# Attention and mixture-of-experts block on eight cores: one score bank per head, and several instructions moved

### Which function is being tuned?

```python
x = x + conv_ref(ln(x))                  # x: (8, 16, 16, 96)
t = t + moe(ln(t))                       # t: the 256 tokens of an image
# conv_ref, per image (8 heads of 12 channels, windows of 4x4 tokens):
xc = mean of x over each window          # 16 windows
attn = softmax(qc kc^T * scale); idx = top 4 windows of each window and head
xo = attn @ vc
yo = fine attention of each token to the tokens of its 4 chosen windows
z = 0.5 * dwconv3x3(upsample(xo)) + 0.5 * yo
out = dwconv3x3(z) @ pw_w.T + pw_b
# moe: gate, best 2 of 4 experts, gelu(t @ w1 + b1) @ w2 + b2, weighted sum
```

### Which lines change?

Each head's first and second scores share one bank, so `lower` of the third pair no longer waits for exponentials, and pair 2's `scores_a` comes after pair 0's `lower`. The replication matmuls write bank 0 and stand ahead of the last `scores_b`. Three DVE memsets move behind the maxima. The row means of `pw` move ahead of ACT's `stacked(0)`, and POOL makes the tap weights before `xo_diag`. PE's head becomes transpose, both poolings, transpose, then one filler of 2 blocks (256 columns) where there were one of 1 block and one of 4. The later banks are renumbered to fit.

```diff
--- before.py
+++ after.py
@@ -184,12 +184,12 @@
 
         XT, POOLED, COARSE, VPROJ = (4, 5), 1, 6, 7
         KQ, STACK = (2, 3), (4, 5, 2, 3)
-        SCORE_A, SCORE_B, PV = (0, 1, 4, 5, 2, 3, 6, 7), (0, 1, 4, 5, 0, 1, 2, 3), (7, 4)
+        SCORES, REPLICA, PV = (0, 1, 4, 5, 2, 3, 6, 7), 0, (1, 4)
         VC_AT, SC_AT = TOK, 2 * NWIN
-        CONV, ZMAP = (0, 1), (COARSE, 3)
-        XT2, GATE, UP = (6, 7), 0, (2, 3, 4, 5)
-
-        Y = [(0, 0), (1, 1), (6, 6), (7, UP[0])]
+        CONV, ZMAP = (6, 7), (2, 3)
+        XT2, GATE, UP = (0, 1), 6, (2, 3, 4, 5)
+
+        Y = [(6, 6), (7, 7), (0, 0), (1, UP[0])]
         WARM_FIRST, WARM_LATER = 7, 5
 
         x_in = [sem(f"x_in_{c}") for c in range(CHUNKS)]
@@ -293,10 +293,6 @@
                 nc.gpsimd.tensor_scalar(x_mid[:, c, 0:C], xs[:, c, :], mean_var[:, c, 0:1], None, ALU.subtract).then_inc(x_centred, 1)
             nc.gpsimd.tensor_copy(x_mid[:, :, AT_MEAN:COLS], mean_var[:, :, 0:1]).then_inc(x_columns, 1)
 
-            pool.wait_ge(xo_scaled, 1)
-            pool.wait_ge(ind_in, 16)
-            nc.gpsimd.tensor_tensor(xo_diag[:, :, :], xo_own[:, :, :], own_head.unsqueeze(2).to_broadcast([P, HEADS, D]),
-                                    ALU.mult).then_inc(xo_done, 1)
             pool.wait_ge(small_in, 16)
             pool.wait_ge(pw_mean_done, 1)
             nc.gpsimd.tensor_scalar(pw_mid[:, 0:C], pw_sb, pw_mid[:, AT_MEAN:COLS], None, ALU.subtract).then_inc(pw_centred, 1)
@@ -305,6 +301,10 @@
             for n, k in enumerate(PE_TAPS):
                 nc.gpsimd.tensor_scalar(tap_w[:, n, :], pw_mid[0:C, :], small_sb[0:C, S_DW + k:S_DW + k + 1], None,
                                         ALU.mult).then_inc(taps_ready, 1)
+            pool.wait_ge(xo_scaled, 1)
+            pool.wait_ge(ind_in, 16)
+            nc.gpsimd.tensor_tensor(xo_diag[:, :, :], xo_own[:, :, :], own_head.unsqueeze(2).to_broadcast([P, HEADS, D]),
+                                    ALU.mult).then_inc(xo_done, 1)
 
             pool.wait_ge(w1_in, 16)
             for e in range(EXPERTS):
@@ -353,7 +353,7 @@
 
             def exp_chunks(h, some):
                 act.wait_ge(b_psum, h + 1)
-                scores = bank(SCORE_B[h]).rearrange("p (c q) -> p c q", c=CHUNKS)
+                scores = bank(SCORES[h]).rearrange("p (c q) -> p c q", c=CHUNKS)
                 nc.scalar.activation(probs[:, h, some, :], scores[:, some, :], ACT.Exp, scale=SCALE).then_inc(exp_done, 1)
 
             def exps(h):
@@ -365,6 +365,8 @@
             act.wait_ge(top_neg_done, 1)
             nc.scalar.activation(ec[:, :], bank(COARSE)[:, SC_AT:SC_AT + NWIN], ACT.Exp, bias=top_neg[:, 0:1], scale=COARSE_SCALE,
                                  accum_out=ec_sum[:, 0:1]).then_inc(ec_done, 1)
+            act.wait_ge(small_in, 16)
+            nc.scalar.activation(pw_part[:, :], pw_sb, ACT.Copy, scale=1.0 / C, accum_out=pw_mid[:, AT_MEAN:COLS]).then_inc(pw_mean_done, 1)
             stacked(0)
             stacked(1)
 
@@ -374,8 +376,6 @@
             act.wait_ge(xo_psum, 1)
             nc.scalar.activation(xo_own[:, :, :].rearrange("p h d -> p (h d)"), bank(COARSE)[:, 0:C], ACT.Identity,
                                  scale=ec_rec[:, 0:1]).then_inc(xo_scaled, 1)
-            act.wait_ge(small_in, 16)
-            nc.scalar.activation(pw_part[:, :], pw_sb, ACT.Copy, scale=1.0 / C, accum_out=pw_mid[:, AT_MEAN:COLS]).then_inc(pw_mean_done, 1)
             for h in range(HEADS - 2):
                 exps(h)
 
@@ -494,24 +494,24 @@
             nc.vector.tensor_copy(ecT[:, :], bank(COARSE)[0:NWIN, 0:P]).then_inc(ecT_done, 1)
             dve.wait_ge(ec_done, 1)
             nc.vector.reciprocal(ec_rec[:, :], ec_sum[:, :]).then_inc(ec_rec_done, 1)
+
+            def maxima(h, heads):
+                dve.wait_ge(a_psum, h + heads)
+                some = ps[:, SCORES[h]:SCORES[h] + heads, :].rearrange("p b (c k) -> p (b c) k", c=CHUNKS)
+                nc.vector.tensor_reduce(row_max[:, h:h + heads, :].rearrange("p h c -> p (h c)"), some, AX.X, ALU.max).then_inc(a_max, heads)
+
+            for t in range(PAIRS):
+                maxima(2 * t, 2)
             nc.vector.memset(z_mid[:, :, :], 0.0).then_inc(z_zero, 1)
             nc.vector.memset(z_left[:, :, :], 0.0).then_inc(z_zero, 1)
             nc.vector.memset(g_prob[:, :, :], -1.0).then_inc(g_set, 1)
 
-            def maxima(h, heads):
-                dve.wait_ge(a_psum, h + heads)
-                some = ps[:, SCORE_A[h]:SCORE_A[h] + heads, :].rearrange("p b (c k) -> p (b c) k", c=CHUNKS)
-                nc.vector.tensor_reduce(row_max[:, h:h + heads, :].rearrange("p h c -> p (h c)"), some, AX.X, ALU.max).then_inc(a_max, heads)
-
-            for t in range(PAIRS):
-                maxima(2 * t, 2)
-
             dve.wait_ge(rep_psum, 1)
             dve.wait_ge(upc_in, 16)
             dve.wait_ge(upb_in, 16)
-            nc.vector.tensor_tensor(up_a[:, :], bank(COARSE)[:, 0:C], upc_sb[:, U_W:U_W + C], ALU.mult).then_inc(up_a_done, 1)
+            nc.vector.tensor_tensor(up_a[:, :], bank(REPLICA)[:, 0:C], upc_sb[:, U_W:U_W + C], ALU.mult).then_inc(up_a_done, 1)
             rows = slice(0, TAPS_B * NWIN)
-            nc.vector.tensor_tensor(upb_sb[rows, B_W:B_W + C], bank(COARSE)[rows, P:P + C], upb_sb[rows, B_W:B_W + C],
+            nc.vector.tensor_tensor(upb_sb[rows, B_W:B_W + C], bank(REPLICA)[rows, P:P + C], upb_sb[rows, B_W:B_W + C],
                                     ALU.mult).then_inc(up_a_done, 1)
 
 
@@ -654,12 +654,11 @@
                 pe.wait_ge(xn_done, c + 1)
                 nc.tensor.transpose(bank(XT[c])[0:C, 0:P], xn[:, c, :], ident[:, :]).then_inc(xt_psum, 1)
 
+            turn_chunk(0)
             pool_chunk(0)
-            turn_chunk(0)
-            keep_warm(WARM_TURN, WARM_FIRST, 1)
+            pool_chunk(1)
             turn_chunk(1)
-            pool_chunk(1)
-            keep_warm(WARM_HEAD, WARM_FIRST)
+            keep_warm(WARM_HEAD, WARM_FIRST, 2)
 
             def project(g, w, tok, first=False):
                 for i, n in enumerate((1, 0)):
@@ -712,7 +711,7 @@
                 for c in range(CHUNKS):
                     for h in (2 * t, 2 * t + 1):
                         rows, _ = head_rows(h)
-                        ins = nc.tensor.matmul(bank(SCORE_A[h])[:, TOK * c:TOK * c + TOK], kq_st[rows, t, 1, P * c:P * c + P],
+                        ins = nc.tensor.matmul(bank(SCORES[h])[:, TOK * c:TOK * c + TOK], kq_st[rows, t, 1, P * c:P * c + P],
                                                kq_st[rows, t, 0, :], start=True, stop=True)
                         if c == CHUNKS - 1:
                             ins.then_inc(a_psum, 1)
@@ -722,7 +721,7 @@
                 for c in range(CHUNKS):
                     for h in (2 * t, 2 * t + 1):
                         at = HALF * ((h + 1 - own) % 2)
-                        dst = bank(SCORE_B[h]).rearrange("p (c q) -> p c q", c=CHUNKS)
+                        dst = bank(SCORES[h]).rearrange("p (c q) -> p c q", c=CHUNKS)
                         ins = nc.tensor.matmul(dst[:, :, P * c + at:P * c + at + HALF], row_max[at:at + HALF, h, c:c + 1].to_broadcast([HALF, P]),
                                                neg_ident[at:at + HALF, at:at + HALF].unsqueeze(1).to_broadcast([HALF, CHUNKS, HALF]),
                                                start=(c == 0 and not own), stop=False, skip_group_check=True)
@@ -736,7 +735,7 @@
                 for c in range(CHUNKS):
                     for h in (2 * t, 2 * t + 1):
                         rows, _ = head_rows(h)
-                        ins = nc.tensor.matmul(bank(SCORE_B[h])[:, TOK * c:TOK * c + TOK], kq_st[rows, t, 0, P * c:P * c + P],
+                        ins = nc.tensor.matmul(bank(SCORES[h])[:, TOK * c:TOK * c + TOK], kq_st[rows, t, 0, P * c:P * c + P],
                                                kq_st[rows, t, 1, :], start=False, stop=True, skip_group_check=True)
                         if c == CHUNKS - 1:
                             ins.then_inc(b_psum, 1)
@@ -769,11 +768,11 @@
             pe.wait_ge(ecT_done, 1)
             pe.wait_ge(vc_done, 1)
             nc.tensor.matmul(bank(COARSE)[:, 0:C], ecT[:, :], vc[:, :], start=True, stop=True).then_inc(xo_psum, 1)
-            pe.wait_ge(kq_ready, PAIRS)
-            scores_a(2)
             pe.wait_ge(neg_ready, 1)
             pe.wait_ge(a_max, 2)
             lower(0, 0)
+            pe.wait_ge(kq_ready, PAIRS)
+            scores_a(2)
             scores_b(0)
             pe.wait_ge(a_max, 4)
             lower(1, 0)
@@ -782,18 +781,18 @@
             scores_a(3)
             scores_b(1)
             pe.wait_ge(a_max, 6)
-            pe.wait_ge(exp_done, 2)
             lower(2, 0)
             scores_b(2)
             pe.wait_ge(a_max, HEADS)
             lower(3, 0)
-            scores_b(3)
             pe.wait_ge(xo_done, 1)
             pe.wait_ge(upc_in, 16)
+            pe.wait_ge(exp_done, 1)
```

(5 more changed lines are left out.)

### What does the profiler show before the change?

The page is one execution under the profiler, slowest core; times in us unless marked ns, Lnnn a source line. Parts: engine busy times, 40 slices in busy tenths (PEclk is TensorE's granted clock), DMA queues, the critical chain, the costliest instruction groups (busy, mean ns, idle before and its releaser), DMA issues.

```text
span 40.5 us, 897 instructions; the slowest of 8 cores (39.8 to 40.5 us)
## 1 busy us (share of the span) xinstructions
PE 36.9 (91%) x306; PEld 30.0 (74%) x306; DVE 25.3 (62%) x98; ACT 20.7 (51%) x55; POOL 18.5 (46%) x37
## 2 busy tenths in 40 slices
PE   1999999999999997999999999999999999999600
PEld 1243478996777894779599899737999999999500
DVE  0868677288999999204444597095510789996500
ACT  0391370467877479698030599624693355333000
POOL 3997650596000799999999800550079000000000
PEclk9999999999999999999999999999999999999999
DMA  0190649997989950100000000000000000000021
GB/s 0 16 157 7 125 54 209 213 145 159 289 220 238 255 193 20 24 0 0 0 0 0 0 0 8 16 0 0 0 0 0 0 0 0 0 0 0 0 57 40
DMA packets 1828, 2.47 MB, mean 61 GB/s; under 512 B 720, under 2 KB 1584, under 8 KB 1824
## 3 DMA queue, kind: packets, MB, share of 16 engines
q1 hardware_dynamic: 1616, 2.34, 26.0%
q10 hardware_dynamic: 208, 0.09, 1.4%
HBM read 2.33 MB, written 0.10 MB: 60 GB/s over the span
## 4 chain that ended last, share of the span: by engine, by line
PE 89%; ACT 3%; issue 1%; DVE 1%
PE ps L637 17%; PE ps L877 13%; PE ps L726 6%; PE ps L834 5%; PE ps L748 4%; PE ps L865 4%; PE ps L666 4%; PE ps L866 3%; PE ps L868 3%; PE ps L673 3%; PE ps L715 3%; ACT probs L357 3%; PE ps L739 2%; PE ps L806 2%; PE ps L756 1%; PE ps L675 1%
## 5 line engine op out<-in xcount | busy, mean ns | idle before, releaser
L637 PE MATMUL ps<-const-bfloat16-1.0 128*128 128x512 bf16 (+2 forms) x21 | 7.7, 494 | 0.8 <-PEq L990 0.8
L877 PE MATMUL ps<-w_sb,hid 128*128 128x96 f32 x48 | 6.6, 269 | 0.0
L417 ACT ACTIVATE hid<-ps 128x256 f32<-128x256 f32 x12 | 4.5, 383 | 3.7 <-PE ps L868 3.7
L877 PEld LDWEIGHTS ps<-w_sb,hid 128*128 128x128 f32 x48 | 6.1, 191 | 0.0
L637 PEld LDWEIGHTS ps<-const-bfloat16-1.0 128*128 128x128 bf16 x21 | 2.7, 131 | 3.4 <-issue 2.8
L357 ACT ACTIVATE probs<-ps 128x512 f32<-128x512 f32 (+1 forms) x10 | 4.4, 512 | 1.1 <-PE ps L739 1.1
L504 DVE TENSOR_REDUCE row_max<-ps 128x4 fp32r<-128x1024 f32 x4 | 4.6, 1206 | 0.0
L865 PE MATMUL ps<-t_hi,w_hi 97*128 97x256 f32 x12 | 4.2, 353 | 0.0
L314 POOL TENSOR_TENSOR w_lo<-w_sb,w_hi 97x384 fp32r<-97x384 f32 x4 | 4.0, 1001 | 0.3
L726 PE MATMUL ps<-neg_ident,row_max 64*128 64x128 f32 x32 | 3.3, 283 | 0.4 <-ACT probs L357 0.2
L866 PE MATMUL ps<-t_hi,w_lo 97*128 97x256 f32 x12 | 3.3, 281 | 0.0
(11 more groups left out here) (163 smaller groups left out, 82.9 us busy)
## 6 DMA issues: line engine op xcount, KB each, us to landing
w_sb<-in_w SPq DMA_DIRECT2D x1, 672.0 KB, 8.3
w_sb<-in_w SPq DMA_DIRECT2D x1, 576.0 KB, 9.0
upc_sb<-in_upc SPq DMA_DIRECT2D x1, 248.0 KB, 4.3
b_sb<-in_b SPq DMA_DIRECT2D x1, 192.0 KB, 9.0
choose_b<-in_choose SPq DMA_DIRECT2D x1, 112.0 KB, 3.2
ind_b<-in_ind SPq DMA_DIRECT2D x1, 104.0 KB, 2.1
small_sb<-in_small SPq DMA_DIRECT2D x1, 103.7 KB, 3.4
out<-acc SPq DMA_DIRECT2D x2, 48.0 KB, 1.5
```

Source lines behind the costliest of these rows:

```text
L417: nc.scalar.activation(hid[:, n, :], bank(UP[n % len(UP)])[:, 0:TOK], ACT.Gelu).then_inc(hid_done, 1)
L637: nc.tensor.matmul(bank(k)[:, 0:blocks * P], ones(P), ones(blocks * P), start=True, stop=True)
L877: ins = nc.tensor.matmul(bank(Y[e][c])[:, C * c:C * c + C], hid[:, n, P * c:P * c + P], w2_sb[:, n, :], start=(j == 0 and (c == 0 or Y[e][ ...
```

### How fast was the old version?

| | us |
|---|---|
| median of 3 runs (range) | 42.03 (42.03 to 42.11) |
| profiled execution, own time | 42.2 |
| its span, slowest core (all cores) | 40.5 (39.8 to 40.5) |
| PE / PEld busy | 36.9 / 30.0 |
| DVE / ACT / POOL busy | 25.3 / 20.7 / 18.5 |
| chain of waits, share of PE / ACT / DVE | 89% / 3% / 1% |

### Faster or slower?

Faster: a run takes 0.88% less time than it did.

| | before | after |
|---|---|---|
| median of 6 runs (range), us | 42.08 (42.03 to 42.16) | 41.73 (41.70 to 41.79) |
| ratio, 95% interval | | 0.9912 (0.9893 to 0.9931) |
| profiled execution, own time, us | 42.2 | 41.7 |
| span of the slowest core, us | 40.5 | 40.0 |
| spans of all cores, us | 39.8 to 40.5 | 39.6 to 40.0 |

0.35 us faster, clear of noise, where 0.55 us was forecast; 41.73 lies in the range. A second series of the changed kernel gave 0.9924 (0.9896 to 0.9953). Such a core is called late in what follows, and an execution without one undisturbed.

The account below looks back on a forecast made before the run. PE was taken to bound the kernel nearly everywhere, 89% of the chain of waits. Head 0.35 plus scores 0.2 made 0.55 us, with everything behind shifting along: 42.03 - 0.55 = 41.5 us, range 41.2 to 41.9.

Parts of the forecast that it names:

- The head: Coarse projection, waiting behind a four-block filler until 6.43 us, should start near 6.1; 0.35 us gained, travelling on to the scores.
- The scores: PE's wait until 15.6 us for two exponentials goes and the reductions start sooner; 0.2 us gained.
- the 1.08 us of exponentials: Chain's wait between second and third pair of heads; removing it gives far less, as third reduction and PE end late.
- the reductions no longer binding: In the scores, reductions can start sooner after the first scores and, with the earlier head, stop binding; within the 0.2 us.
- The replication's place: Replication matmuls change places with the last scores, delaying the last exponentials, but weighing has other work first; no term.
- The moves on ACT and POOL: Moved work on these two engines fills idle time; 0 us.
- The way to the other side: Less head filler delays PE's higher rate by a microsecond or two; projections lose about 1 us, 42.5 us; slower 0.10.

### Why was the prediction right in direction and range, and high by half?

**The head, forecast as 0.35 us, gave 0.12.** This is the step that failed: "the coarse projection waits behind a four-block filler ... 0.35 us gained ... the gain travels on to the scores". The mechanism is there: on the slowest core (core 6), whose PE was still at its lower level in the head (512 filler columns in 0.43 us), the coarse projection started at 6.25 us where it had started at 6.43, and the four projections behind it at 6.62 where they had started at 7.04. The size was wrong for three reasons.

First, part was given back at once. With both poolings ahead of it the second transpose ends 0.21 us later (6.03 for 5.82 us), and its readers, the copy and then the low part on DVE, come later too (6.38 for 6.16). `qbd`, an operand of the coarse scores that DVE makes behind that, is ready at 7.00, only 0.1 us sooner than before, so the coarse scores wait for it: 0.28 us in the chain for 0.14 before. The first matmul of `stack`, which prepares the operands of the scores, came 0.28 us earlier, not 0.42. The prediction priced what PE gained and not what the same order did to DVE. Whatever PE gains ahead of this wait is lost in it: on four cores with a late start in the new head the four projections began at 6.54 to 6.73 us, and the first `stack` at 9.38 on all four.

Second, the core on which the sum was worked out was an extreme. Its two coarse projections took 0.61 us, as on a core that is known to have stayed at the lower level (0.60); on core 5 of the same execution they took 0.36 behind a filler just as slow. Counted from the cores with a low clock in the head that are not extreme (first `stack` at 9.50 us there, 9.51 to 9.55 with the old head in the changed kernel), the new head's 9.38 is worth 0.12 to 0.17 us. The execution itself took 42.2 us, against a median of 42.08.

Third, the gain shrinks to nothing at the higher level. On core 0, which ran its four-block filler in 0.23 us, the first `stack` came at 9.01 us before and 9.03 after. How many cores are at the lower level, and for how long, differs between executions. With the head changed alone the kernel went from 42.07 us to 0.9972 of it (0.9943 to 1.0001).

The Trainium skill, in "TensorE: Matmul & The Clock Gate", Part 1, says that the point at which PE reaches its higher level varies from run to run of one kernel, because the monitor that sets its clock runs freely and does not start with the kernel. The trace agrees, as between cores: in one execution of the kernel before, the same filler of 512 columns took 0.23 us on core 0 and 0.43 on core 6.

**The scores, forecast as 0.2 us, gave 0.24.** With everything but the head changed the kernel took 41.87 us, 0.9943 (0.9918 to 0.9969). Both profiles show it on all eight cores, whatever their clock in the head: first scores to end of the weighing 9.12 to 9.16 us before, 8.92 to 8.94 after. The reading that the 1.08 us of exponentials in the chain were worth far less than 1.08, because the third reduction and PE itself were nearly as late, was right: with the wait gone, `lower` of the third pair and the weighing both came 0.3 us earlier relative to the first scores, and 0.13 of it went in the weighing, which took 1.94 us for 1.81. Of the 0.24, about 0.13 hangs on the three DVE memsets that moved behind the maxima: with them ahead again, the kernel took 0.9948 (0.9922 to 0.9974) of the time before and the first `lower` came at 12.55 us for 12.41, with DVE in the chain. The prediction had counted on the reductions no longer binding; the first one still does, since the first `lower` now stands ahead of the third pair's scores. The rest, 0.1 us, goes to the dropped wait and the new order by subtraction; neither was run alone.

**The replication's place, forecast as neutral, was neutral.** In the changed kernel the replication matmuls stand ahead of the last scores. The weighing did wait for exponentials, 0.23 and 0.35 us on its weight loads, and lasted 1.94 us for 1.81; with the replication behind the last scores again these waits were gone and the kernel took 0.9916 (0.9887 to 0.9945) of the time before, against 0.9912, because the weighing then began 0.1 us later. The moves on ACT and POOL stand in no chain of waits.

**The way to the other side was real, its price and its frequency were not as told.** It was put as a rise of PE's clock put off by a microsecond or two, 42.5 us. No profiled core showed a rise late by so little: either the four projections behind the coarse ones (from 6.2 to 7.0 us on) ran at the higher level, or the core stayed low through the scores and into the weighing. With the head changed alone such a core had the higher level only shortly before 28.19 us. Late cores took 48.1 to 48.5 us, but for one of 45.3, against 39.5 to 40.3 for their neighbours. They came in 2 of 12 executions of the changed kernel (about 50 us each), in 5 of 10 with the head changed alone, in 3 of 9 with the replication put back and in 7 of 12 with the memsets put back. There was 1 in 12 executions with the filler at four blocks in the new order, none in 10 with the old head in the changed kernel and none in 55 of the kernel before. So the new head brings the late core (17 of 43 executions against none of 65); which part of it does stays open. The typical time does not see it; whoever runs the kernel would.

The main cause of the measured 0.35 us is thus the score stage (0.24 us: maxima that start at once and a `lower` that waits for no exponential), and the shorter path to the projections adds 0.12, on cores whose clock is still low there. The 0.12 alone is not clear of noise; that the two parts, measured apart, add up to the whole speaks for it.

### What carries over to other kernels?

A time worked out on the slowest core of one execution holds what was accidental in it: look at a second core, with the clock in its other state, before a saving in the warm-up stretch is counted in full. A wait that leaves the chain is worth its length less what ends next, and an order that brings one reader forward puts another back, so follow both. And before fillers in a warm-up are cut or moved, run enough executions to see whether every core still reaches the higher clock in time: the first six of the changed kernel showed no late core.

### What did the runs show of the hardware?

The lower level of PE's clock can last through half a kernel although PE is busy over 90% of the time. On the late core of the execution with the head changed alone, PE was busy for all 7 us from 5 to 12 us and for 7.91 of the 8 us behind them, and still ran four projections of 256 columns in 1.01 us (0.55 elsewhere) and the weighing in 2.70 us (1.94), until shortly before 28.19 us. The mean granted clock of that core reads 0.992, so the level has to be read from durations there. What PE had done until 6.25 us differed from the kernel before by 0.33 us less of filler at the lower level (0.21 for 0.11 and 0.43) and by the order of the transposes and poolings.

One section of the Trainium skill, "TensorE: Matmul & The Clock Gate", Part 1, puts the cost of the ramp at under 1% of a typical kernel's span. Here the spread between cores alone is more. In the profiled execution of the kernel before, the cores took 39.8 to 40.5 us (1.8%), and most of that goes back to the head on cores at the lower level (first `stack` 0.65 us apart on cores 0 and 6). On the late core, 48.4 us against 40.0 of its neighbour, it is 21%.

What stays open: whether the halved filler alone, in the old order, would have the late core (not tried), what the filler's length and the order each contribute to it, and why its share differed so between variants with the same head (2 of 12, 5 of 10, 3 of 9, 7 of 12). Chance and the chip may have a part in that, since the second series of the changed kernel, which had both of its late cores, and the one with the filler at four blocks ran on another chip than the rest of the variants. Nor was the wait for the exponentials dropped alone, with the order and the memsets left as they were.
